# Dequantizing one down-projection chunk ahead, and casting the first layernorm's output chunk by chunk

**Trace summary.** The page is one execution under the profiler, slowest core; times in us unless marked ns, Lnnn a source line. Parts: engine busy times, 40 slices in busy tenths (PEclk is TensorE's granted clock), DMA queues, the critical chain, the costliest instruction groups (busy, mean ns, idle before and its releaser), DMA issues.

```text
span 3218.9 us, 31750 instructions; the slowest of 8 cores (3137.1 to 3218.9 us)
## 1 busy us (share of the span) xinstructions
PE 2242.8 (70%) x11856; PEld 1040.8 (32%) x11856; DVE 689.7 (21%) x721; ACT 427.3 (13%) x884; POOL 440.5 (14%) x469
## 2 busy tenths in 40 slices
PE   0899987778776468725568677776777767676662
PEld 0344467775332223202223223232322223222210
DVE  0000000001101410132232322313233232231346
ACT  0111212222213121140001000010100001000022
POOL 2000000000000010002222222222222222220200
PEclk9999999999797678858888889888988889788855
DMA  9552233231165224709989989798998979976802
GB/s 131 80 88 34 40 56 54 43 50 41 43 134 85 79 89 104 121 0 90 98 79 94 88 78 100 70 104 79 87 91 78 101 72 82 80 75 51 79 7 104
DMA packets 729858, 246.12 MB, mean 76 GB/s; under 512 B 597520, under 2 KB 716352, under 8 KB 729696
## 3 DMA queue, kind: packets, MB, share of 16 engines
q0 software_dynamic: 627184, 189.54, 60.3%
q1 hardware_dynamic: 102528, 54.55, 6.1%
HBM read 404.10 MB, written 25.17 MB: 133 GB/s over the span
## 4 chain that ended last, share of the span: by engine, by line
PE 52%; DMA 25%; DVE 10%; issue 6%; ACT 3%; another core or an unknown queue 3%; POOL 1%; DVEq 0%; ACTq 0%; SPq 0%; POOLq 0%
PE pp L805 18%; PE pp L356 10%; DMA s_us<-sexpu 10%; PE pp L761 8%; DMA v_scr<-s_qev 6%; DVE s_dq L733 4%; PE pp L480 4%; PE pp L564 3%; DMA s_wo<-woutT 3%; PE pp L613 3%; PE pp L391 2%; DMA s_ds<-sexpd 2%; DVE s_uq L712 2%; DMA s_vp<-v_scr 1%
## 5 line engine op out<-in xcount | busy, mean ns | idle before, releaser
L805 PE MATMUL pp<-s_x,s_dq 128*128 128x512 bf16 x2048 | 588.8, 453 | 294.4 <-DVE s_dq L733 294.4
L761 PE MATMUL pp<-s_xlnb,s_uq 128*128 128x512 bf16 x2048 | 511.9, 407 | 181.6 <-DVE s_uq L712 180.6
L805 PEld LDWEIGHTS pp<-s_x,s_dq 128*128 128x128 bf16 x2048 | 222.5, 113 | 660.2 <-issue 521.7
L356 PE MATMUL pp<-s_xbf,s_wq 128*128 128x512 bf16 x1536 | 334.2, 381 | 95.2 <-DMA s_wq<-wqkvT 95.2
L761 PEld LDWEIGHTS pp<-s_xlnb,s_uq 128*128 128x128 bf16 x2048 | 208.8, 103 | 470.9 <-issue 268.0
L813 DVE TENSOR_TENSOR s_acc<-pp,s_acc 128x512 f32<-128x512 f32 x256 | 177.0, 691 | 633.3 <-PE pp L805 633.3
L391 PE MATMUL pp<-s_wq,s_xbf 128*128 128x128 bf16 x4096 | 261.7, 226 | 68.2 <-ACT s_qev L401 67.3
L773 ACT ACTIVATE s_x<-pp,s_bu 128x512 bf16<-128x512 f32 x128 | 88.0, 687 | 1441.1 <-PE pp L768 1441.1
L391 PEld LDWEIGHTS pp<-s_wq,s_xbf 128*128 128x128 bf16 x4096 | 245.6, 101 | 84.4 <-issue 77.8
L712 DVE SCALAR_TENSOR_TENSOR s_uq<-s_uq,s_us 128x2048 bf16<-128x2048 bf16 x64 | 145.3, 2289 | 469.0 <-DMA s_us<-sexpu 469.0
L356 PEld LDWEIGHTS pp<-s_xbf,s_wq 128*128 128x128 bf16 x1536 | 150.8, 98 | 278.1 <-issue 98.5
(11 more groups left out here) (83 smaller groups left out, 986.3 us busy)
## 6 DMA issues: line engine op xcount, KB each, us to landing
s_uq<-wupqT POOLq DMA_DIRECT2D x64, 512.0 KB, 14.7
s_us<-sexpu POOLq DMA_DIRECT2D x64, 512.0 KB, 19.5
s_dq<-wdnqT POOLq DMA_DIRECT2D x128, 256.0 KB, 5.0
s_ds<-sexpd POOLq DMA_DIRECT2D x128, 256.0 KB, 5.8
s_wq<-wqkvT POOLq DMA_DIRECT2D x24, 1024.0 KB, 9.7
s_vp<-v_scr SPq DMA_DIRECT2D x16, 1024.0 KB, 6.6
s_wo<-woutT POOLq DMA_DIRECT2D x16, 1024.0 KB, 12.2
s_xbf<-xT POOLq DMA_DIRECT2D x16, 512.0 KB, 34.5
```

The lines of the kernel that those rows point to most:

```text
L356: e.matmul(pp[bank][:, 0:tn], buf[:, dc * PA + oc * 128: dc * PA + oc * 128 + 128], s_xbf[:, dc * T + t0: dc * T + t0 + tn], start=(dc == ...
L761: e.matmul(pp[bank][:, 0:tn], uq_v[u % NBUF][:, dc, :], s_xlnb[:, dc * TO + t0: dc * TO + t0 + tn], start=(dc == 0), stop=False)),
L805: e.matmul(pp[bank][:, 0:tn], dq_v[key % NBUF][:, i, :], s_x2[:, i * TO + t0: i * TO + t0 + tn], start=(i == 0), stop=(i == GS - 1))),
```

**Old kernel.**

| what | value |
|---|---|
| time, median of 3 runs | 3251.18 us (3222.41 to 3295.15) |
| the profiled execution's own time | 3220.52 us |
| its span, slowest core | 3218.9 us (cores 3137.1 to 3218.9) |
| TensorE busy | 2242.8 us, 70% |
| VectorE busy | 689.7 us, 21% |
| ScalarE busy | 427.3 us, 13% |
| GpSimd busy | 440.5 us, 14% |
| mean granted TensorE clock | 0.853 to 0.859 |
| share of the chain that ended last | PE 52%, DMA 25%, DVE 10% |

**Computes.**

```python
def dequant4bit(q, scale):
    return (q.astype(jnp.float32) - 7.5) * jnp.repeat(scale, BLOCK, axis=1)
# attention
q, k, v = jnp.split(jnp.einsum('bsh,oh->bso', x, w_qkv) + b_qkv, 3, axis=-1)
probs = softmax(jnp.einsum('bqh,bkh->bqk', q, k) / sqrt(H))
attn = jnp.einsum('bsh,oh->bso', jnp.einsum('bqk,bkh->bqh', probs, v), w_out) + b_out
x = layernorm(x + attn)
# feed-forward, D 2048, hidden 8192, R 16
y1 = x @ dequant4bit(w_up_q, w_up_scale).T + b_up + x @ w_up_lora_a @ w_up_lora_b
x2 = relu(y1)
y2 = x2 @ dequant4bit(w_down_q, w_down_scale).T + b_down + x2 @ w_down_lora_a @ w_down_lora_b
x = layernorm(x + y2)
```

**Patch.** It has two parts. In the down stage, the dequantization of the next chunk is issued on VectorE before the matmuls and accumulations of the current chunk; the first chunk of all is dequantized in its place, and the first chunk of a later group is dequantized in the last chunk of the group before. Behind the second attention half, each of ScalarE's 32 casts waits only for what it reads: for the first token half the load from DRAM, for the second half the layernorm's operation on the same chunk. The rank-16 matmuls wait for their own cast instead of for the last one.

```diff
@@ layernorm
+            apply_dve = {}
             for dc in range(DC):
...
+                apply_dve[dc] = dve.n
             bank_free["ln_po"] = po.n
+            return apply_dve
@@ behind the second attention half
-        first_x = [(dacc, dsn_acc), (dve, endB["dve"]), (po, endB["po"]),
-                   (pe, pe_wo_end)]
+        first_x = [(pe, pe_wo_end), (act, endB["act"])]
+        act_xlnb_dc = {}
+        last_t0 = TBS[-1][0] if NQB > 1 else None
         for (t0r, tnr) in TBS:
             for dc in range(DC):
+                w = list(first_x)
+                first_x = []
+                if t0r == last_t0 or NQB == 1:
+                    w.append((dve, ln1_apply_dve[dc]))
+                else:
+                    w.append((dacc, dsn_acc))
                 E("a", (lambda e, dc=dc, t0r=t0r, tnr=tnr:
                         e.activation(s_xlnb[:, dc * TO + t0r: dc * TO + t0r + tnr],
                                      s_acc[:, dc * TO + t0r: dc * TO + t0r + tnr], AF.Copy)),
-                  waits=first_x, inc=act)
-                first_x = []
+                  waits=w, inc=act)
+                act_xlnb_dc[(t0r, dc)] = act.n
@@ rank-16 matmuls of the up projection
-                  waits=([(act, act_xlnb), (dve, bank_free.get("lnrows", 0))]
-                         if dc == 0 else []),
+                  waits=([(act, act_xlnb_dc[(t0, dc)])] +
+                         ([(dve, bank_free.get("lnrows", 0))] if dc == 0 else [])),
@@ down stage
             for dc in range(DC):
                 key = gi * DC + dc
-                deq_dn(key)
+                if dc == 0 and gi == 0:
+                    deq_dn(key)
+                if key + 1 < NG * DC and key + 1 > max(dn_dve, default=-1):
+                    deq_dn(key + 1)
                 for bi, (t0, tn) in enumerate(TBS):
```

More of the change, by code:

```diff
@@ L645, in build_program @@
             if qblk == NQB - 1:
-                layernorm(s_xln, 0, QBS, dve_h1, None, tok0, QBS,
-                          acc_dst=s_acc, acc_stride=TO)
+                ln1_apply_dve = layernorm(s_xln, 0, QBS, dve_h1, None, tok0, QBS,
+                                          acc_dst=s_acc, acc_stride=TO)
             else:
```

**Effect.** New time over old: 0.937, so faster.

The kernel after takes 3032.89 us (median of 9 runs, 3005.28 to 3162.3), the kernel before in the pooled runs 3273.16 us (median of 10). The ratio of the two is 0.937, 95% interval 0.930 to 0.944: faster by 6.3%.

The account below looks back on a forecast made before the run. TensorE in the down projection was taken as bounded by VectorE's dequantization, with weight loads the next limit. 3251 - 200 (down stages) - 24 (casts and rank-16 matmuls) = 3027 us, shaded to 3040; range 2980 to 3125 us.

Parts of the forecast that it names:

- The main cause: Down projection: TensorE waits 294.4 us, 121 times, for dequantization behind the previous chunk's accumulations; all that wait can leave the path.
- 200 us forecast in the down stages: 8 down stages: dequantizing ahead, under the current chunk's matmuls, saves 25 us in each, 200 us.
- 85 us a stage instead of 110: Down stage: at 5.3 us a chunk, a stage takes 85 us instead of 110.
- the next limit: Down stages: weight loads limit next, 0.52 MB a chunk at 107 GB/s, 4.9 us a chunk or 78 us a stage.
- The estimate of 5.3 us: Down stage: time per chunk, taking 4.9 us at 107 GB/s to 5.3 us with landing time and three buffers.
- the allowance made for landing and buffers: Down stage: landing time and three buffers raise a chunk from 4.9 to 5.3 us, a stage from 78 to 85 us.
- The second part: Behind the first layernorm: casts and rank-16 matmuls follow the applies chunk by chunk; queued weight loads start about 24 us sooner.
- The up stages were to give nothing: Up stages: already load-bound, so they give no saving.
- The forecast had added 13 us to its sum: Whole kernel: 3027 us shaded to 3040, since eight cores loading harder together may not all get 107 GB/s.
- The forecast way to a loss: Down stages: loads stay at 76 GB/s, waiting dequantization delays accumulation 0.8 us a chunk, 102 us; 3330 us; chance slower 0.02.
- The other half of that case: Down stages, in the no-gain-or-loss case: the loads can't go above 76 GB/s.

**Why the prediction was right in its time, and wrong about what limits the stages now.**

**The main cause was named rightly.** The kernel became faster because VectorE dequantizes the next weight chunk of the down projection ahead of the two accumulations of the current one, so that TensorE no longer stands still in every chunk for 1.2 us of dequantization and 0.7 us of accumulation. With this part alone the kernel took 0.943 (0.930 to 0.957) of the time before; the whole change took 0.937 (0.930 to 0.944). The 8 down stages went from 897 to 697 us, mean of the cores, and to 711 us with this part alone. Two more buffers without the new order left them at 871 us and TensorE's wait for the dequantization at 277.8 us on the slowest core (294.4 us before), so it was the order that had to change.

**The size of the gain was right: 200 us forecast in the down stages, 201 us measured.** The forecast took 85 us a stage instead of 110; the stages took 87 us on average, from 112. The forecast time of 3040 us stands beside a median of 3033 us; by the ratio, 3251 times 0.937 is 3047 us.

**What had been forecast as the next limit was wrong.** The prediction said that weight loads become the limit by their rate: 0.52 MB a chunk at 107 GB/s, 4.9 us, and 5.3 us with landing time and three buffers. The main limit is the way around the three buffers: from the end of a chunk's matmuls over the issue and the landing of the next load into its buffer and the dequantization to the matmuls that use it. The chain of waits of the kernel after shows it in the first down stage (start and length in us, what ran; `PE pp` are a chunk's matmuls, `POOL s_dq` GpSimd's issue of the weights' load, `DMA s_ds` the scales' load until it lands, `DVE s_acc` an accumulation):

```profile
1565.20 6.16 PE pp L818 x16
...
1571.40 0.50 issue
1571.90 0.86 POOL s_dq L167
1572.77 7.14 DMA s_ds<-sexpd
...
1580.31 0.84 issue
1581.14 0.69 DVE s_acc L826
1581.84 0.14 issue
1581.98 6.30 PE pp L818 x16
1588.28 0.02 issue
...
1588.82 0.86 POOL s_dq L167
1589.69 5.39 DMA s_ds<-sexpd
```

A chunk's matmuls end at 1571.4 us; only then are the loads into its buffer issued; they land at 1579.9 us; the dequantization and the held-up accumulation follow, and the matmuls of the chunk in that buffer end at 1588.3 us. TensorE had used up the other two buffers at 1578.3 us and stood idle for 3.7 us. That is 16.9 us for three chunks, 5.6 us each, beside the mean of 697/128 = 5.4 us. With five buffers and the same bytes the down stages fell from 697 to 565 us, although the loads then took 11.8 and 12.6 us to land instead of 6.1 and 7.1; with half the bytes and three buffers they took 580 us. The up stages did not pay for it: up and down stages together went from 1390 to 1267 us. The loads of a down stage ran at 118 GB/s with five buffers and at 101 with three (first seven groups, mean of the cores), so neither 101 nor the forecast's 107 GB/s was a limit. In the kernel before, the same way around was hidden, because a chunk took 897/128 = 7.0 us and three of them 21 us: on the slowest core VectorE waited 47.0 us for these loads before the change and 292.0 us after it. The estimate of 5.3 us came out close because the allowance made for landing and buffers covered by chance what the rate did not.

For the landing itself the Trainium skill, page "DMA: Bandwidth & Descriptors", section "Anatomy of one DMA — SWDGE (gpsimd) path", gives a fit of 2.0 us plus bytes over 436e3; for the 256 KB that land that makes an estimate of 2.6 us. The traces do not agree: 5.0 and 5.8 us before, 6.1 and 7.1 us after, with other loads under way; the measurement decides.

**The wait was only part of what was saved.** The prediction counted the 200 us as waiting time. Averaged over the cores, TensorE's waits in the down stages fell by 111 us (308 to 197) and its busy time in the same 2048 matmuls by 94 us (586 to 492). The busy times by stretch of the kernel before show two sets of 16 matmuls:

```profile
core 7: us, PE busy (x) PEld busy (x) DVE busy (x) ACT busy (x) POOL busy (x), PEclk, DMA share, GB/s
1643.40:1647.20 3.80, 3.61 (x16) 1.49 (x16) 0.69 (x1) 0.00 (x0) 0.20 (x1) 1.00 1.09 88
1649.20:1654.60 5.40, 5.30 (x16) 1.87 (x16) 0.69 (x1) 0.00 (x0) 0.16 (x1) 0.68 1.08 99
```

At a granted clock of 1.00, that is 2.4 GHz, a set takes 3.61 us; at a mean of 0.68, part of it at 1.2 GHz, 5.30 us. The engine had stood idle for about 2 us ahead of each set. After the change it stood still for more than 0.2 us about 65 times per core instead of 121, and in one place 48 matmuls in a row took 12.22 us, 4.1 us a set. The busy time stayed at 587 us with five buffers in the old order; it was 482 us with the new order alone and 460 us with five buffers and the whole change, where TensorE stood still about 19 times. The Trainium skill, page "TensorE: Matmul & The Clock Gate", Part 1, says that the default state is throttled and that activity releases the throttle; the mean granted clock of the down stages agrees, 0.84 with the 121 stops and 0.89 after. So the 200 us came about as the sum of a smaller fall in waiting than forecast and a clock that the forecast did not count.

**The second part was sized well.** The forecast gave 24 us to the casts and rank-16 matmuls that start chunk by chunk. The stretch from the last layernorm operation to the first up matmul went from 57.7 to 31.7 us, and to 31 us with this part alone.

**The up stages were to give nothing; they lost 18 us** (675 to 693 us). With the casts' part alone they took 670 us, with the dequantization part alone 722 us, so it seems to go with the quicker down stages; but these two kernels with the same order in the down stages, 693 and 722 us, differ by more than the 18 us. Why was not tried. The forecast had added 13 us to its sum in case eight cores slow each other's loads; the up stages used up about as much, so the time fits partly by luck.

**The forecast way to a loss did not come, and its mechanism was there.** A dequantization that waits for its load does hold up the accumulation behind it: TensorE's waits now end mostly with that accumulation. The prediction priced this at 0.8 us in every chunk, 102 us. With the dequantization put between the two accumulations, the down stages of cores 0 to 3 were 37 us shorter, between 4 us longer and 68 us shorter: an estimate, from one execution, of about a third of that price. It agrees with the chain of the kernel after, which on each core goes over such an accumulation in 42 to 47 of the 128 chunks. The other half of that case, loads that cannot exceed 76 GB/s, is excluded by the 94 GB/s of the first down stage after the change.

**What to carry to other kernels.**

When an in-order engine both prepares the next operand and retires the last result, put the preparation first, and read the price of the old order as the wait plus the clock that the wait costs. Then look for the next limit in the chain, not in the DMA share: if it goes load, preparation, use, and back to the issue of the next load, divide that way around by the number of buffers before blaming the rate. Here two more buffers were worth a further 131 us in the down stages, but only after the order had been put right.

**What the runs showed that had not been expected.**

The DMA engines' busy share told nothing of spare rate: it stood at 0.98 in the kernel before over a stretch of 400 us in the feed-forward block, at 1.06 after and at 1.15 with five buffers, while the loads rose from 87 to 93 and 99 GB/s:

```profile
2000.00:2400.00 400.00, 293.94 (x1115) 116.94 (x1116) 120.38 (x117) 21.99 (x32) 95.15 (x100) 0.88 0.98 87
```
```profile
2000.00:2400.00 400.00, 297.00 (x1215) 123.40 (x1213) 118.17 (x115) 27.48 (x40) 99.64 (x103) 0.88 1.06 93
```
```profile
2000.00:2400.00 400.00, 293.77 (x1277) 126.63 (x1275) 133.82 (x134) 24.74 (x36) 107.60 (x113) 0.88 1.15 99
```

These are the same 400 us, counted from the start of each execution, of the kernel before, the kernel after and the kernel after with five buffers, each on its slowest core; the last two columns are the share and GB/s. Over the down stages alone (first seven groups, mean of the cores) the share went from 1.11 at 101 GB/s with three buffers to 1.32 at 118 GB/s with five. A share near one is no proof that the loads are at their limit.
